# Order tables for the stages of a windowed-attention block, with pooling, splits and maps laid out anew

### What does this kernel compute?

```python
# x: (2, 128, 56, 56); C 128, 8 heads of 16, blocks of 8x8 pixels, window 7x7
x = x + dwconv3x3(x, pos_w) + pos_b                      # position convolution
Q = tokens(x)
blk = mean of x over each 8x8 block                      # 49 blocks
scores = lin(gelu(lin(blk, s1)), s2); K_sel = blk[top_k(scores, 4)]
y_cmp = mha(Q, blk, blk); y_sel = mha(Q, K_sel, K_sel)   # each with its own weights
y_win = softmax(q . k over the 49 pixels of the 7x7 window, edges repeated) . v, projected
g = softmax(lin(layernorm(Q), g_w))                      # three gates per pixel
y = g0 * y_cmp + g1 * y_sel + g2 * y_win + Q
t = dwconv3x3(lin(y, pin_w), dw_w); x1, x2 = split(t)
out = layernorm(y + lin(gelu(x1) * x2, pout_w))
```

### What does the change do?

Nearly all stages behind the constants are written anew; what is computed stays the same. In short:

- Every engine walks through its own table of jobs (PE_ORDER and so on), with a bank of PSUM for each job in a table, in place of the common loop over steps. The first block-mean matmuls come ahead of the splits of the bands, the last of the compressed-attention scores and eight of the 16 maxima ahead of the first window scores, the first hidden maps behind window scores 30, and only products 0 ahead of the last window products.
- The identity is loaded by a transfer of its own ahead of the other constants; the vector constants come with the quarter image.
- The position convolution is cut by rows, not columns, so that the first band needs only the first rows.
- Block means: the image arrives with pixels on partitions; GpSimd adds two row pairs, and 21 float32 matmuls with indicator matrices give the nine shifted sums of each block.
- Splits: ScalarE writes each of the three bf16 parts out of PSUM; TensorE subtracts a part by a matmul with -I into the same bank. VectorE's residuals and GpSimd's third parts go.
- The sums of the softmax are spread by a shuffle on VectorE in place of a float32 matmul.
- VectorE's taps read the hidden map in PSUM, the middle tap is ScalarE's, and the copies T go. The maps lie row by row, with bands of rows.
- GpSimd adds the window's share, copies the bands' features and computes the second outputs in halves; all six gated products of the MLP are VectorE's.

```diff
-
-
-RUNS = ((0, 11), (11, 18))
...
+D_RUNS = (((0, 3), (3, 5)), ((11, 19), (19, 27)))
+P_ROWS = ((5, 11), (27, 32))
...
-PIN_AT = (25, 32, 39)
-M_AT = (26, 28, 29, 31, 34, 35, 36, 36, 40, 41, 41, 42)
-TAP_AT = (25, 26, 28, 28, 29, 30, 30, 31, 33, 33, 34, 35, 37, 37, 37, 37, 39, 39, 39, 39, 39, 40, 40, 40)
...
+PE_ORDER = table("""
+    conv0 conv1 gate_w0 conv2 conv3 conv4 conv5 query0 pool0 values0 key0 key1 key2 logits0 values1 rest0 pool1 rest1 logits1 query1 pool2 pool3 query2
+    query3 logits2 rest2 block0 bias0 rest3 rank0 values2 index0 key3 rest4 chosen0 maxima0 keys0 rest5 maxima1 fold_b0 rest6 gates0 fold_q0 rest7 maxima2
+    maxima3 fold_v0 cscores0 maxima4 turn0 gates1 fold_t0 values3 maxima5 cscores1 cscores2 maxima6 cscores3 weights0 maxima7 scores0 scores1 scores2
+    mixed0 turn1 attend0 scores3 attend1 scores4 attend2 maxima8 maxima9 scores5 attend3 scores6 attend4 scores7 attend5 attend6 weights1 attend7 scores8
+    maxima10 scores9 maxima11 scores10 mixed1 scores11 weights2 maxima12 attend8 scores12 attend9 turn2 scores13 maxima13 maxima14 weights3 attend10
+    maxima15 scores14 attend11 scores15 mixed2 turn3 project0 attend12 scores16 attend13 scores17 attend14 scores18 attend15 scores19 mixed3 attend16
+    scores20 attend17 scores21 attend18 scores22 attend19 scores23 attend20 scores24 attend21 attend22 scores25 attend23 scores26 project1 attend24
+    scores27 attend25 scores28 attend26 scores29 attend27 scores30 hidden0 attend28 hidden1 attend29 scores31 project2 attend30 products0 attend31
+    products1 products2 products3 hidden2 hidden3 products4 project3 products5 products6 products7 hidden4 hidden5 products8 products9 products10
+    products11 norm0 norm1 variance0 norm2 variance1 variance2""")
+ACT_ORDER = table("""
+    diag0 diag1 identities0 diag2 gate_w0 feature_rows0 feature_rows1 value_rows0 split0 squares0 value_rows1 split1 parts1 squares1 split2 split3
+    squares2 split4 score_hidden0 table0 split5 gate_std0 split6 value_rows2 gate_exp0 split7 split8 split9 split10 gates0 fold_q0 split11 fold_v0 gates1
...
+    conv0 conv1 centre0 logits0 logits1 means0 logits2 block0 bias0 rank0 gate_shift0 index0 chosen0 gate_norm0 maxima0 keys0 maxima1 fold_b0 maxima2
+    maxima3 cshift0 maxima4 turn0 cgate0 maxima5 cshift1 maxima6 cshift2 maxima7 cgate1 turn1 mixed0 cgate2 maxima8 maxima9 cshift3 maxima10 cgate3
+    maxima11 spread0 mixed1 maxima12 turn2 maxima13 maxima14 maxima15 shares0 mixed2 turn3 project0 spread1 mixed3 shares1 spread2 project1 shares2 taps0
+    spread3 project2 taps1 gated0 shares3 taps2 project3 gated1 taps3 taps4 taps5 gated2 gated3 gated4 gated5 normalized0 normalized1 normalized2""")
+POOL_ORDER = table("""
+    setup0 pairs0 band0 pairs1 band1 features0 band2 band3 diagonals0 diagonals1 normalized0 taps0 normalized1 normalized2 taps1 taps2 normalized3 taps3
+    taps4 taps5 taps6 window0 taps7 window1 rows0 second0 window2 rows1 second1 second2 second3 second4 second5 window3 rows2 second6 second7 second8
+    second9 second10 second11""")
...
-            sp.dma_start(cst[:], c32).then_inc(sem("cst_loaded"), 16)
-            sp.dma_start(W[:, 0:WFIRST], wts[:, 0:WFIRST]).then_inc(sem("wqkv_loaded"), 16)
...
+                if kind == "ident":
+                    sp.dma_start(ident, c32[:, CI:CI + C]).then_inc(sem("ident_loaded"), 16)
...
-            def third_part(t):
-                pool.wait_ge(sem("second_part"), t + 1)
-                g.tensor_tensor(pk[t][:, 2, :], pr[t % 3][:, 0:QN[t] + KN[t]], pk[t][:, 1, :], ALU.subtract).then_inc(sem("parts_ready"), 1)
...
+                if kind == "pairs":
+                    pool.wait_ge(sem(f"image_loaded{n}"), 16)
+                    lo, hi = ((0, HALF_CHUNKS), (HALF_CHUNKS, CHUNKS))[n]
+                    x4 = XT[0:CHUNK, C * lo:C * hi].rearrange("p (y j c) -> p y j c", j=BLOCK // 2, c=C)
+                    g.tensor_tensor(x4[:, :, 1, :], x4[:, :, 1, :], x4[:, :, 2, :], ALU.add).then_inc(sem("row_pairs"), 1)
...
+                if kind == "window":
...
+                    g.tensor_tensor(YF[:, cols], YF[:, cols], GW[n % 2][:, 0:QN[n]], ALU.add).then_inc(sem("w_y"), 1)
...
+                if kind == "pool":
...
+                    into = bank(BANK["pool", 0])
+                    for by in range(*POOLED[n]):
+                        for form, (j, lo, hi) in enumerate(((0, -NP9 // 3, NP9), (1, 0, NP9), (3, 0, 4 * NP9 // 3))):
+                            c = by * BLOCK // 2 + j
+                            skip = max(0, -(NP9 * by + lo))
+                            end = min(hi, NP9 * (NBS - by))
+                            last = mm(into[:, NP9 * by + lo + skip:NP9 * by + end], XT[0:CHUNK, C * c:C * (c + 1)],
+                                      cst[0:CHUNK, IND0[form] + skip:IND0[form] + end - lo], start=(c == 0), stop=(c == CHUNKS - 1), skip_group_check=True)
...
-                    if kind == "sums":
-                        pe.wait_ge(sem("w_out"), n + 1)
...
+                if kind == "rest":
+
+                    t, part = divmod(n, 2)
+                    for name, lo, m, done in (("query", 0, QN[t], "split_q"), ("key", QN[t], KN[t], "split_k")):
+                        pe.wait_ge(sem(done), 3 * t + part + 1)
+                        mm(bank(BANK[name, t], C, m), nident[:], pk[t][:, part, lo:lo + m], start=False, stop=(part == 1), skip_group_check=True).then_inc(sem(f"rest_{name}"), 1)
...
-            act.dma_start(XQ, xq).then_inc(sem("xq_loaded"), 16)
-            act.dma_start(XF[:], xf).then_inc(sem("xf_loaded"), 16)
...
-                        _, _, _, yn, _ = PARTS[n]
-                        for grp in range(2):
-                            a(T[n][grp][:], bank(b0 + grp, C, QS * yn).rearrange("p (a b) -> p a b", b=yn), ACT.Copy).then_inc(sem("t_read"), 1)
...
-                    if kind == "sums":
-
-                        if n >= 1:
-                            act.wait_ge(sem("w_y"), n)
-                        a(RS[:, 0:2 * QN[n]], bank(b0, C, 2 * QN[n]), ACT.Ln).then_inc(sem(f"bank_free{b0}"), 1)
-                        act.wait_ge(sem(f"bank_free{b0}"), freed)
-                        a(RS[:, 0:2 * QN[n]], RS[:, 0:2 * QN[n]], ACT.Exp, scale=-1.0).then_inc(sem("w_recip"), 1)
-                if q == GATES_AT - 1:
-                    act.wait_ge(sem("g_stored"), 3)
...
+                if kind == "split":
+
...
+                    for name, lo, m, bias, done in (("query", 0, QN[t], V_BQ + 2, "split_q"), ("key", QN[t], KN[t], V_BK + 2, "split_k")):
+                        act.wait_ge(sem(f"{name}_done"), t + 1)
+                        if part:
+                            act.wait_ge(sem(f"rest_{name}"), 2 * t + part)
+                        ins = a(pk[t][:, part, lo:lo + m], bank(BANK[name, t], C, m), ACT.Identity, bias=v(bias))
+                        ins.then_inc(sem(done), 1)
...
+                if kind == "middle":
...
+                    act.wait_ge(sem("hidden_done"), n + 1)
+                    src = bank(BANK["hidden", n], C, QS * yn).rearrange("p (a b) -> p a b", b=QS)[:, o0 - y0:o0 - y0 + on, 0:OUT]
+                    a(AC[h][grp][:].rearrange("p (a b) -> p a b", b=OUT), src, ACT.Copy, scale=v(V_DW + 9 * grp + 4)).then_inc(sem("middle"), 1)
...
-            def residual(t):
...
-                for k, (lo, n, bias) in enumerate(((0, QN[t], V_BQ + 2), (QN[t], KN[t], V_BK + 2))):
-                    dve.wait_ge(sem("first_part"), 2 * t + k + 1)
-                    ve.scalar_tensor_tensor(out=pr[t % 3][:, lo:lo + n], in0=bank(b0 + k, C, n), scalar=v(bias), in1=pk[t][:, 0, lo:lo + n],
-                                            op0=ALU.add, op1=ALU.subtract).then_inc(sem("residual"), 1)
...
-            s5 = S[:].rearrange("p k (y r) b -> p k y r b", r=BLOCK)
-            v5 = VS[:].rearrange("p d k (y b) -> p d k y b", b=NBS)
-            ve.tensor_tensor(v5[:, 0, :, 1:, :], v5[:, 0, :, 1:, :], s5[:, :, 0:NBS - 1, BLOCK - 1, :], ALU.add)
-            link(ve.tensor_tensor(v5[:, 2, :, 0:NBS - 1, :], v5[:, 2, :, 0:NBS - 1, :], s5[:, :, 1:, 0, :], ALU.add))
-            link(ve.tensor_tensor(VSw[:], VS[:].rearrange("p d k n -> p (d k) n"), bc(c1[:, 0:9].unsqueeze(2), [128, 9, NBLK]), ALU.mult))
-            link(ve.tensor_reduce(blk[:], VSw[:].rearrange("p t n -> p n t"), AX.X, ALU.add))
...
+                if kind == "means":
+
+                    dve.wait_ge(sem("pool_done"), len(POOLED))
+                    ps = bank(BANK["pool", 0], C, NBS * NP9).rearrange("p (y t x) -> p y t x", y=NBS, t=9)
+                    dve.wait_ge(sem("c1"), 2)
...
+                    dve.wait_ge(*read_out("pool", 0))
+                    link(ve.tensor_reduce(blk[:].rearrange("p (y x) -> p y x", y=NBS), VSw[:].rearrange("p y t x -> p y x t"), AX.X, ALU.add))
+                    ve.tensor_scalar(blk[:], blk[:], 1.0 / BLOCK ** 2, v(V_POSB), ALU.mult, ALU.add).then_inc(sem("blk_ready"), 1)
...
+                if kind == "spread":
...
```

(73 more changed lines are left out.)

1505 lines of the change are left out of this document (708 added, 797 removed).

### Where does the old version spend its time?

The page is one execution under the profiler, slowest core; times in us unless marked ns, Lnnn a source line. Parts: engine busy times, 40 slices in busy tenths (PEclk is TensorE's granted clock), DMA queues, the critical chain, the costliest instruction groups (busy, mean ns, idle before and its releaser), DMA issues.

```text
span 155.8 us, 2728 instructions; the slowest of 8 cores (147.9 to 155.8 us)
## 1 busy us (share of the span) xinstructions
PE 123.8 (79%) x948; PEld 87.1 (56%) x948; DVE 106.6 (68%) x254; ACT 63.8 (41%) x146; POOL 67.0 (43%) x111
## 2 busy tenths in 40 slices
PE   6304997295637999998899996999999995899850
PEld 2002454275326766654566665586798793895730
DVE  0199019998983559749966797550999997995033
ACT  3006137453901114664447336634532583110391
POOL 3006980430541000008890997515344969682100
PEclk9999999955555559999999999999999999556996
DMA  3999998455764510142000000000000000000003
GB/s 92 248 284 287 158 163 155 112 144 142 166 207 109 143 34 0 24 122 72 6 0 2 4 2 0 6 0 0 4 0 0 4 0 0 0 2 0 0 0 103
DMA packets 10746, 10.89 MB, mean 70 GB/s; under 512 B 5486, under 2 KB 10222, under 8 KB 10350
## 3 DMA queue, kind: packets, MB, share of 16 engines
q1 hardware_dynamic: 10446, 8.57, 23.9%
q10 hardware_dynamic: 288, 2.16, 4.9%
HBM read 6.16 MB, written 0.40 MB: 42 GB/s over the span
## 4 chain that ended last, share of the span: by engine, by line
PE 53%; DVE 17%; POOL 12%; DMA 8%; ACT 4%; issue 4%; SPq 0%; POOLq 0%; DVEq 0%
PE banks L766 13%; DMA cst<-in_c 8%; PE banks L839 5%; PE banks L803 4%; PE banks L822 3%; PE banks L739 3%; PE banks L786 3%; DVE wn L1225 3%; POOL XQ L465 3%; PE banks L750 2%; POOL WT L448 2%; PE banks L794 2%; PE banks L800 2%; PE banks L759 2%; PE banks L797 2%
## 5 line engine op out<-in xcount | busy, mean ns | idle before, releaser
L936 ACT ACTIVATE P<-banks 126x480 f32<-126x480 f32 (+5 forms) x32 | 14.5, 453 | 31.8 <-PE banks L822 31.6
L1197 DVE SCALAR_TENSOR_TENSOR AC<-T,vec,AC 128x224 f32<-128x224 f32 (+7 forms) x48 | 26.6, 620 | 0.0
L766 PE MATMUL banks<-D,WT 128*128 128x196 f32 (+2 forms) x144 | 24.1, 332 | 1.1 <-POOL D L543 1.0
L766 PEld LDWEIGHTS banks<-D,WT 128*128 128x128 f32 x144 | 22.6, 226 | 2.4 <-issue 1.6
L478 POOL TENSOR_TENSOR Pn<-Ex,rg 121x392 f32<-121x392 f32 (+1 forms) x14 | 7.3, 546 | 30.6 <-DVE rg L1168 30.3
L1225 DVE TENSOR_REDUCE wn<-banks 128x4 f32<-128x784 f32 (+2 forms) x16 | 13.6, 884 | 2.9 <-PE banks L786 2.8
L624 PE MATMUL banks<-XQ,WT 128*128 128x448 f32 (+1 forms) x18 | 8.7, 634 | 8.4 <-ACT WT L853 8.4
L452 POOL TENSOR_TENSOR pk<-pr,pk 128x722 bf16<-128x722 f32 (+1 forms) x4 | 5.8, 1455 | 14.8 <-ACT pk L864 14.8
L786 PE MATMUL banks<-K,Q 126*64 126x196 bf16 (+2 forms) x128 | 9.4, 290 | 3.4 <-DVE wn L1225 1.4
L624 PEld LDWEIGHTS banks<-XQ,WT 128*128 128x128 f32 x18 | 4.0, 227 | 13.2 <-issue 12.4
L839 PE MATMUL banks<-P,Vw 126*17 126x120 f32 (+5 forms) x256 | 10.7, 243 | 0.0
(11 more groups left out here) (221 smaller groups left out, 266.6 us busy)
## 6 DMA issues: line engine op xcount, KB each, us to landing
K<-pk SPq DMA_DIRECT2D x18, 122.5 KB, 2.4
XF<-in_xf ACTq DMA_DIRECT2D x1, 1568.0 KB, 11.8
XF<-in_dwr SPq DMA_DIRECT2D x1, 1152.0 KB, 7.0
W<-in_wts SPq DMA_DIRECT2D x1, 1056.0 KB
Q<-pk SPq DMA_DIRECT2D x18, 58.0 KB, 2.1
K<-in_cmask SPq DMA_DIRECT2D x3, 245.0 KB, 14.8
K<-pk SPq DMA_DIRECT2D x6, 96.2 KB, 2.2
XQ<-in_xq ACTq DMA_DIRECT2D x1, 544.5 KB, 6.2
```

The source lines that it names most:

```text
L766: last = mm(bank(b0, C, zn, zn * at0), WT[:, dy, part, C * grp:C * (grp + 1)], D[h][:, part, dy:dy + OUT, :].rearrange("p r c -> p (r c)") ...
L936: a(P[q % 4][0:keys, 0:n], bank(SCORE_BANKS[q % 2], keys, n), ACT.Exp, scale=SCALE).then_inc(sem("w_exp"), 1)
L1197: ve.scalar_tensor_tensor(out=o, in0=src, scalar=v(V_DW + 9 * grp + SIDE_TAPS[k]), in1=o, op0=ALU.mult, op1=ALU.add).then_inc(sem(f"conv{g ...
```

### What were the times without the change?

| | |
|---|---|
| time of three runs, median (range) | 156.96 us (156.57 to 158.02) |
| profiled execution, slowest core | 155.8 us (cores 147.9 to 155.8) |
| TensorE busy | 123.8 us (79%) |
| VectorE busy | 106.6 us (68%) |
| ScalarE, GpSimd busy | 63.8 us, 67.0 us |
| granted clock of TensorE, mean | 0.872 |
| first window scores, in the chain of waits | 61.63 us |

### Faster or slower?

New time over old: 0.888, so faster.

The kernel after the change takes 139.9 us (138.8 to 143.5), the kernel before 157.1 us on the same chip; the ratio is 0.888, with an interval of 0.882 to 0.893. In some executions the cores of one die run at a lower granted clock throughout, so the times of the experiments are medians of the executions without that, in which the kernel before takes 156.5 us and the kernel after 139.5 us. Stages are compared on core 3 (152.0 us before, 134.3 us after, each near the usual span of its kernel's cores).

The account below looks back on a forecast made before the run. Bounds taken in turn: the constants' load, VectorE's block-mean chain, then TensorE and finally VectorE's taps. The sum was 157 less 4, 6, 3, 3 and 2, plus 4, giving 143 us, range 134 to 151 us.

Parts of the forecast that it names:

- An early load of the identity: At the start: a small separate transfer for the identity should bring the diagonals about 4 us forward.
- The means bring the first maxima 6 us forward: Front: block means shrink on VectorE from about 13 us to two or three operations, residuals go; 6 us for first maxima.
- A clock that stays high more often: TensorE, at granted clock 0.50 and busy 7.13 of 12 us behind the means: a clock more often high gives 3 us.
- The softmax sums leave TensorE: Softmax: its sums no longer run on TensorE, a gain of about 3 us.
- The taps cost 4 us: VectorE's 48 taps, 26.6 us, all start behind the first hidden maps, moved from step 25 to 30: about 4 us cost.
- The tail gives 2 us: End: finer halves on GpSimd and row sums ahead of the second outputs should give back 2 us.
- The strongest way to be slower: Window steps keep about 1.8 us each from 61.6 us: hidden maps at 115, end at 162; slower by over 1%: 0.04.

### Why was the prediction right in its size, and where its steps missed?

The prediction said 143 us (134 to 151) for 157 us before; the kernel takes 139.9 us. **The main cause of the gain is that TensorE's queue became dense in the two places where it used to idle between small dependent jobs, so that its clock stays at its upper level of 2.4 GHz, and that the block means no longer hold the queue up.** The old kernel with hardly anything changed but 47 idle matmuls in TensorE's gaps took 148.2 us: filling the gaps, and with them the halved clock, was worth 8.3 us. The old kernel without its chain of image sums took 151.1 us: 5.4 us. With both it took 142.6 us, so 13.9 of the 17 us are what these two cost the old kernel. That the new kernel gains them by its order is read from its trace: TensorE's work at full clock (busy time times granted clock) even rose, from 110.1 to 115.9 us on core 3, while its lost time fell from 41.9 to 18.4 us. When gaps were opened in the new kernel again, by leaving its pooling matmuls out, it took 145.1 us in place of 139.5.

The Trainium skill, TensorE: Matmul & The Clock Gate, Part 1: The HAM clock gate, says that the default state of the clock is the throttled one and that activity releases it. The traces agree: the old kernel's stage behind the first maxima, TensorE busy 13.27 of 18.4 us, had a mean granted clock of 0.59, and the same jobs with idle matmuls between them had 1.00.

Step by step:

- **An early load of the identity brings the diagonals 4 us forward: the start came forward, but the identity was not the reason, and the end did not follow.** The convolution's matmuls started at 7.5 us in place of 11.4 (medians of the eight cores). With identity and constants in one transfer again they started at 8.2 us and the kernel took 140.1 us in place of 139.5, within the noise. So the transfer of its own brought some 0.7 us of the start; what brought the rest, and what the earlier start is worth at the end, was not tested. It did not bring the first maxima forward, which come later than before. The 11.90 us of the constants' transfer at the head of the chain of waits don't show by themselves what a shorter one would give.
- **The means bring the first maxima 6 us forward: about right for what the chain cost, wrong in place.** Without its image sums the old kernel took 5.4 us less, and part of that was clock: their gap of 3.94 us in TensorE's queue had halved the clock ahead of the first maxima (0.85 in that stage, 1.00 without the sums). Not everything on TensorE's queue stood behind the chain; three of the four bands' projections ran beside it. In the new kernel the block means came only 0.4 us earlier on core 3 (34.2 for 34.6 us) and no earlier in the median of the cores, and the first maxima 4.6 us later (40.8 for 36.2 us), since residuals, pooling and other small jobs now stand ahead of them. The gain is taken in the window phase, out of which work has gone: 40.3 us in place of 64.3. What moved was the order; a single early event was the wrong yardstick.
- **A clock that stays high more often gives 3 us: the mechanism right, the size the largest miss.** It measured 8.3 us in the old kernel. The prediction had the two numbers, clock 0.50 with TensorE 7.13 of 12 us busy, and 0.62 at the end, and priced at most the first. From the rows of the kernel before on core 3: 13.27 us busy at 0.59 and 24.53 us busy at 0.82 are 5.4 and 4.4 us above full clock, 9.8 us in all, of which 8.3 came back in the kernel's time and 9.0 on this core. A third stage, 19.92 us busy at 0.85, adds 3.0 us, and that part came back with the image sums left out. Such a product is an upper bound rather than a price.
- **The softmax sums leave TensorE and give 3 us: not in the total.** The passes are gone (3.6 us busy), but pooling (5.1 us), the matmuls with the negative identity (3.8 us) and dearer projections came in, and the work rose by 5.8 us net. Most of it fell where TensorE had idled and so cost little, or even paid: with the pooling left out and nothing in its place the new kernel took 145.1 us, 5.6 us more, its clock in two stretches of the front falling from 0.90 and 1.00 to 0.78 and 0.72.
- **The taps cost 4 us since they all start behind the hidden maps: the cost did not come.** The premise was that the hidden maps come late and VectorE needs 45 us behind them. They came earlier (95.8 for 102.3 us on core 3), the taps took 22.9 us in place of 26.6, and from the hidden maps to the end passed 38.5 us in place of 49.7, with fewer window steps left behind them. What the taps' new place is worth alone was not tested. The taps' new price is mostly not the PSUM source: read from copies of the maps in SBUF they took 529 ns each, 481 from PSUM and 620 in the old kernel.
- **The tail gives 2 us: about right for its length (33.1 to 31.4 us), with more in it.** Its lost time fell by 7.4 us while 5.7 us more of TensorE's work went into it. The 36 products which ran at the lower clock as one block of 7.14 us behind two waits are spread.
- **The strongest way to be slower, window steps keeping a pace of 1.8 us and the end at 162 us, did not come about.** The 32 window steps of core 3 start 1.15 us apart in the mean, 2.01 us before, since other work that used to stand between them is done ahead of the window phase, in time that used to be lost. (The 61.6 us from which the prediction counted are where the scores enter the chain of waits; they started at 58.3 us on that core.)

So the total was met in good part by luck, because errors cancelled: the clock was put 5.3 us too low and the taps' 4 us of cost did not come, while the identity and the sums together were put up to 7 us too high. One cost was missing altogether: window queries, keys and the output projection now read their maps across the rows of a band, in steps of 35 and of 8 elements, and a pass of the projection over 232 elements takes 608 ns in place of 376. With these reads in order the kernel took 135.8 us, so this part of the change costs 3 to 4 us; the prediction gave it no price. The Trainium skill, Advanced Engine Details and Errata, SBUF Cachelines, says that SBUF has lines of 16 bytes and that an access to a different line each time pays a penalty; steps of 35 and of 8 elements of four bytes each reach a different line, and the trace agrees, with 608 ns for 376, and 1083 for 597 in a pass of 490 elements over the keys.

What stays open: the last 3 us between the old kernel with both causes put right (142.6 us) and the kernel after (139.5 us) are a sum of gains and costs that was not taken apart, and the 91 ns that a tap gained without PSUM were not divided between layout and what runs beside them.

### What carries over to other kernels?

Read the granted clock beside the busy time of TensorE: in a stage that is 70% busy with small dependent jobs at clock 0.6, the work at full clock is about busy time times clock, and what is left of the stage bounds what an interleaved order can win. A gap costs twice: its own length, and the slower passes behind it. Fill gaps of TensorE's queue with real work from other stages, even work that another engine did before, and expect that leaving out such work may cost time rather than give it. When a layout is chosen for one engine's sake, look at the passes that now read the map in steps: here they cost 3 to 4 us of what the new order won.

### What did the runs show of the hardware that was not expected?

- Less work for TensorE, a slower kernel: without the pooling matmuls, 5 us of work, the kernel took 145.1 us in place of 139.5, as a gap of 2.2 to 3.0 us opened on every core and the granted clock behind it fell from 1.00 to 0.50 between 34 and 46 us.
- Idle matmuls speed a kernel up: 47 passes with unread results took the old kernel from 156.5 to 148.2 us.
- A fp32 pass whose moving operand lies in steps of 35 elements takes 1083 ns for 490 elements (597 in the kernel before), and one with steps of 8 elements 608 ns for 232 (376 in the kernel before, 381 with the order put back). Four of the former took 3.85 us at a granted clock of 0.57 and two took 1.93 us at 1.00: the lower clock cost these passes nothing. With the order put back, four took 3.24 us at 0.56 and two 0.99 us at 1.00.
- VectorE's multiply-and-add of fp32 maps was quicker from PSUM (481 ns) than from a copy in SBUF of the same layout (529 ns), means over all shapes.
